# Experts' rows added into the output by accumulating indirect DMAs in a graph-and-experts kernel; heads scaled one step sooner

## The chip, the cores and the metric
The kernel runs on one core of a Trainium2 chip. The core has TensorE (PE, matmuls), VectorE (DVE), ScalarE (ACT), GpSimd (POOL) and SyncE (SP), and 16 DMA engines. The metric is device time in microseconds of one execution. Before the change it is 3138.42 us, the median of 3 runs (3136.26 to 3141.09).

## The reference
The input is x, 6250 nodes of 512 features, and 106,250 edges (src, dst). The layer is

```python
x = x + gnn(layernorm(x), edges)      # 4 heads, softmax over a node's edges, W_out, layernorm
x = x + ffn(layernorm(x))             # shared FFN + two banks of 8 experts, top-1 of each
```

The part that matters here is the second line. For each node the result is the node's row, plus a shared feed-forward row, plus for each of two banks the row of the one expert that the router chose, multiplied by its gate:

```python
y = shared(x2)
y = y + bank(x2, Wr_sp, ..., W2_sp)   # y_e * (gate * keep), e = argmax of 8
y = y + bank(x2, Wr_fq, ..., W2_fq)
return x + y
```

An expert is gelu(row @ W1[e] + b1[e]) @ W2[e] + b2[e], 512 to 256 to 512, in float32.

## The kernel before
The kernel is a sequence of stages (phase), with a barrier of all engines between them. Nodes are worked on in 49 tiles of 128 rows (NT = 49; the last has 106 real rows). The long edge stage (aggregate, until 1937 us of the profile) leaves sums of messages in acc. Three stages follow.

**finish_nodes** (until 2573 us) goes over the 49 tiles in software-pipelined steps: in step s every engine calls its functions in a fixed order, each for tile s minus its lag. For a tile t, VectorE adds up the heads (heads, lag 0), ScalarE scales the four heads (scale_heads, L1451), TensorE turns them (turn_heads, into psTF) and ScalarE copies them (copy_heads); TensorE multiplies by W_out (project, lag 2), VectorE and POOL make statistics, and ScalarE writes the normalised row xl (normalise, lag 3, L1493) and issues its store to xl_d. TensorE turns xl (turn_rows, lag 4, into psXF), the router's logits and the shared FFN follow (up and down of tile t, lag 7 and 8), and VectorE forms z = x + gnn + shared, which SP stores to z_d (store_z). Where a batch of tiles ends (batches of 8, 8, 8, 8, 8, 6, 3), VectorE picks the expert of each node and bank (choose), gives every node a place in the expert's list (place: posf, sci) and the gate (gate), and POOL scatters the node numbers to perm_d, two scatters a tile, with lag 15 (scatter, L1166). The orders that matter, written out by hand:

```python
# TensorE
steps([(7, count_up), (1, turn_heads), (4, turn_rows), (2, project), (4, router), (4 + SH, up), (5, turn_logits), (5 + SH, down)])
# ScalarE
steps([(1, scale_heads), (1, copy_heads), (4, copy_rows), (4, copy_logits), (4 + SH, gelu), (6, exp), (3, normalise)])
```

**experts** (from 2574 us) works on 112 tiles of 128 rows, 56 (ET) for each bank, each of one expert. SP loads 128 node numbers from perm_d (ix), POOL gathers those rows of xl_d (gather, L1574, four buffers), TensorE turns them and multiplies twice, VectorE adds the biases (bias_up, bias_down), ScalarE copies and does GELU, and ScalarE's queue stores y to y_d (store, L1653). Rows of the list that no node fills hold the number 6271, past the 6250 real rows. While the second bank runs, POOL gathers the first bank's rows of 40 node tiles back from y_d (gather_part, L1587), SP loads z (load_part), and VectorE adds gate times row (add_part, L1707). VectorE works out the places in y_d (slot) at the start of the stage.

**combine** (L1726 on) gathers what is left of the first bank for 9 tiles (L1741) and the second bank's rows for all 49 (L1745), adds gate times row on VectorE (L1752, L1757), and SP writes out (L1733, L1735).

Of the kernel before, what the change touches and what calls it, by code (L numbers as in the profile page):

```python
# [6 lines left out]
F32 = mybir.dt.float32  # L7
BF16 = mybir.dt.bfloat16
I32 = mybir.dt.int32
# [28 lines left out]
SUMMED = 40  # L38
# [9 lines left out]
def build(nc, a, out, scratch="Internal", phases=9):  # L48
    with ExitStack() as ctx:
# [87 lines left out]
        gate = sb(ctx, "gate", [P, 2 * NT])  # L137
        posf = sb(ctx, "posf", [P, 2 * NT])
        expert_of = sb(ctx, "expert_of", [P, 2 * NT])
        iota8f = sb(ctx, "iota8f", [P, 2 * NE])  # L140
        base = sb(ctx, "base", [P, 2 * NE])
        rowf = sb(ctx, "rowf", [P, 2, NT])
        slot = sb(ctx, "slot", [P, NT, 2], I32)
# [824 lines left out]
        def finish_nodes():  # L968
# [5 lines left out]
            with ExitStack() as c:  # L974
# [32 lines left out]
                toki = sb(c, "toki", [P, NT], I32)  # L1007
# [17 lines left out]
                part = sb(c, "part", [P, B2])  # L1025
                at = sb(c, "at", [P, XB, B2])
# [60 lines left out]
                with nc.Block() as block:  # L1087
                    @block.sync
                    def _(sp):
# [12 lines left out]
                        sp.dma_start(perm_d.rearrange("(p j) a -> p (j a)", p=P), fill[:]).then_inc(filled, 16)  # L1102
# [28 lines left out]
                    def _(pool):  # L1131
                        nc.gpsimd.iota(iota8[:], [[0, 2], [1, NE]], base=0, channel_multiplier=0).then_inc(gz, 1)
                        nc.gpsimd.iota(prow[:], [[0, 1]], base=0, channel_multiplier=1).then_inc(gz, 1)
                        nc.gpsimd.iota(toki[:], [[P, NT]], base=0, channel_multiplier=1).then_inc(gz, 1)
# [24 lines left out]
                        def scatter(t):  # L1159
                            if t == 0:  # L1160
                                pool.wait_ge(filled, 16)
                            k, first, _ = batch_at(t)
                            if t == first:
                                pool.wait_ge(idx_ready, k + 1)
                            for b in range(2):
                                pool.indirect_dma_start(perm_d, bass.IndirectOffsetOnAxis(ap=sci[:, 2 * t + b:2 * t + b + 1], axis=0),  # L1166
                                                        toki[:, t:t + 1], None, bounds_check=2 * REGION * P - 1,
                                                        oob_is_err=False).then_inc(scattered, 16)
# [4 lines left out]
                    def _(dve):  # L1173
# [92 lines left out]
                        def choose(t):  # L1266
# [26 lines left out]
                            nc.vector.tensor_scalar_add(expert_of[:, pairs], low[:, 0:2 * m], float(NE)).then_inc(oh_ready, 1)  # L1293

                        def place(t):
# [19 lines left out]
                            link(nc.vector.tensor_reduce(gate[:, pairs], ex[:, 0:m].rearrange(banks, b=2), AX_X, ALU.add))  # L1315
                            link(nc.vector.reciprocal(gate[:, pairs], gate[:, pairs]))
                            nc.vector.scalar_tensor_tensor(gate[:, pairs], posf[:, pairs], float(CAP), gate[:, pairs], ALU.is_le, ALU.mult).then_inc(gate_ready, 1)
# [9 lines left out]
                        for b in range(2):  # L1327
                            link(nc.vector.tensor_tensor_scan(ends[:, b], ones[:, 0:NE], nt[:, b * NE:(b + 1) * NE], 0.0, ALU.mult, ALU.add))
                            link(nc.vector.tensor_tensor(base[:, b * NE:(b + 1) * NE], ends[:, b], nt[:, b * NE:(b + 1) * NE], ALU.subtract))
# [15 lines left out]
                    def _(pe):  # L1345
# [77 lines left out]
                        def count_up(t):  # L1423
# [4 lines left out]
                            pe.wait_ge(oh_ready, 2 * k + 1)  # L1428
# [14 lines left out]
                    def _(act):  # L1443
# [53 lines left out]
                        steps([(1, scale_heads), (1, copy_heads), (4, copy_rows), (4, copy_logits), (4 + SH, gelu), (6, exp), (3, normalise)])  # L1497
# [6 lines left out]
        def experts():  # L1504
            S, PR = 4, 4
            UP, HID, DOWN = 1, 2, 3
            TOTAL = 2 * ET
            FIRST, LAST_PART = ET + 8, ET + 8 + SUMMED
            assert LAST_PART < TOTAL
            with ExitStack() as c:  # L1510
                ix = sb(c, "ixH", [P, S], I32)
# [5 lines left out]
                y = sb(c, "yH", [P, 2, D])  # L1517
                same = sb(c, "same", [P, NT, NE])
# [4 lines left out]
                part_y = acc_flat[:, SUMMED * D:(SUMMED + PR) * D].rearrange("p (s d) -> p s d", d=D)  # L1523
                assert (SUMMED + PR) * D <= NE * REC
                ix_in, x_in = sems("ix_inH", S), sems("x_inH", S)
                x_turned, xT_ready, up_summed, h_biased = sem("x_turnedH"), sem("xT_readyH"), sem("up_summedH"), sem("h_biased")
                h_ready, h_turned, hT_ready, down_summed = sem("h_readyH"), sem("h_turned"), sem("hT_readyH"), sem("down_summedH")
                y_ready, y_stored, second_in = sem("y_readyH"), sems("y_storedH", 2), sem("second_in")
                part_y_in, part_z_in, part_ready, slots_ready, slot_steps = (sems("part_y_in", PR), sems("part_z_in", PR), sem("part_ready"),
                                                                             sem("slots_ready"), sem("slot_steps"))  # L1530
# [15 lines left out]
                with nc.Block() as block:  # L1546
                    @block.sync
                    def _(sp):
                        def indices(i):
                            tile = value_of(sp, trow_of, i, 2 * REGION - 1)  # L1550
                            if i >= S:
                                sp.wait_ge(x_in[i % S], 16 * (i // S))
                            sp.dma_start(ix[:, i % S:i % S + 1], perm_d.rearrange("(t p) a -> t p a", p=P)[bass.ds(tile, 1)].rearrange("a p b -> p (a b)")
                                         ).then_inc(ix_in[i % S], 16)
# [4 lines left out]

                        def load_part(i):  # L1560
                            if FIRST <= i < LAST_PART:
                                t = i - FIRST
                                if t == 0:
                                    sp.wait_ge(y_ready, ET)
                                sp.dma_start(sums_z[:, t], z_d[t * P:(t + 1) * P, :]).then_inc(part_z_in[t % PR], 16)
                        steps([(0, indices), (0, load_expert), (0, load_part)])
# [288 lines left out]
```

## Time and profile before
| what | us |
|---|---|
| median of 3 runs | 3138.42 |
| the profiled execution | 3137.08 |
| its span | 3135.4 |
| PE busy | 2439.7 (78%) |
| DVE busy | 2121.9 (68%) |
| POOL busy | 1639.6 (52%) |
| ACT busy | 1194.2 (38%) |

Busy times add up the instructions of one engine; they overlap those of the others. Times in the rows are microseconds from the start of the span. A row of a timeline gives start, duration, engine, line, operation, output and inputs, and in square brackets how long the engine had been idle and what it waited for. An "L" with a number is a line of the kernel before. PEld is TensorE's loading of weights, and a name with q (ACTq, SPq, POOLq) is the engine's queue, which issues DMAs and handles semaphores.

### The profile page before, as it was taken

The page shows a single profiled execution, that of the slowest core. Times are in us where ns is not written, and L with a number is a line of the kernel's source. Part 1 is how long each engine was busy: PE and PEld are TensorE (multiplying, and loading weights), DVE is VectorE, ACT ScalarE, POOL GpSimd, SP SyncE. Part 2 cuts the span into 40 slices and gives each one's busy share as a digit, 9 for nine tenths or more (in the row PEclk, how much of TensorE's full clock was granted, in tenths as well). Part 3 has the DMA queues.
Part 4 walks back from the last instruction along what each step waited for, and adds up shares of the span by engine and source line. Part 5 has one row for each costly group of instructions (what it writes and reads, how often), then busy time and mean ns, then how long its engine had stood idle before and what let it go on. Part 6 is the DMA issues. An engine that isn't in the chain of part 4 may idle for free. (4 is left out here: it accounts for less than half of the span.)

```text
span 3135.4 us, 64162 instructions
## 1 busy us (share of the span) xinstructions
PE 2439.7 (78%) x16259; PEld 1908.0 (61%) x16260; DVE 2121.9 (68%) x5199; ACT 1194.2 (38%) x2827; POOL 1639.6 (52%) x1707
## 2 busy tenths in 40 slices
PE   5984777740488888888888887788989859999980
PEld 2444777740487887778888785355555537666650
DVE  5875667686898888888888886556666553334535
ACT  0113666610355555555555553333333322222210
POOL 4774656530377777777777775113333342224426
PEclk9997999975699999999999999899999979999995
DMA  3545777711277777777777776234455436547849
GB/s 105 135 110 149 205 202 210 203 43 1 69 204 201 200 201 202 201 201 200 202 200 200 201 200 187 90 113 108 109 118 123 97 57 220 183 129 244 257 160 347
DMA packets 319181, 516.31 MB, mean 165 GB/s; under 512 B 143491, under 2 KB 157747, under 8 KB 319058
## 3 DMA queue, kind: packets, MB, share of 16 engines
q0 software_dynamic: 95072, 276.43, 32.0%
q1 hardware_dynamic: 186704, 183.37, 22.9%
q10 hardware_dynamic: 37302, 55.27, 4.8%
q8 instruction: 49, 0.80, 0.1%
q14 instruction: 54, 0.44, 0.0%
HBM read 432.65 MB, written 82.96 MB: 164 GB/s over the span
## 5 line engine op out<-in xcount | busy, mean ns | idle before, releaser
L877 POOL DMA_INDIRECT g<-xp_d,ix x832 | 842.1, 1012 | 255.6 <-issue 209.4
L961 PE MATMUL psO<-g,wh 128*128 x5568 | 720.2, 280 | 0.0
L961 PEld LDWEIGHTS psO<-g,wh 128*128 128x128 f32 x5568 | 682.8, 197 | 0.0
L957 PE MATMUL psO<-first,onehot 128*128 128x134 f32 x1856 | 320.7, 296 | 186.2 <-ACT first L943 175.3
L943 ACT ACTIVATE first<-g,first 128x128 f32 x928 | 319.9, 392 | 328.7 <-SPq L859 326.3
L939 ACT ACTIVATE wh<-onehot,d 128x128 f32<-128x128 f32 x928 | 316.5, 388 | 203.7 <-issue 102.9
L957 PEld LDWEIGHTS psO<-first,onehot 128*128 128x128 f32 x1856 | 255.4, 197 | 224.0 <-ACT first L943 205.3
L615 PE MATMUL psV<-t,loT 128*128 128x196 bf16 x2088 | 265.2, 260 | 88.4 <-DVE acc L587 67.4
L908 DVE TENSOR_TENSOR wh<-onehot,d 128x512 f32<-128x512 f32 x464 | 321.0, 692 | 16.0
L550 POOL DMA_INDIRECT gs<-as_d,ixC x232 | 222.5, 959 | 157.3 <-DMA ixC<-srcE 92.4
L925 DVE TENSOR_TENSOR acc<-acc,psO 128x263 f32 x464 | 196.3, 423 | 133.8 <-PE psO L961 117.9
L615 PEld LDWEIGHTS psV<-t,loT 128*128 128x128 bf16 x2088 | 194.7, 101 | 96.3 <-DVE hiT L581 78.4
L1574 POOL DMA_INDIRECT acc<-xl_d,ixH x112 | 106.4, 950 | 240.4 <-PE psTH L1600 198.8
L906 DVE TENSOR_TENSOR onehot<-nodef,d 128x256 f32<-128x256 f32 x464 | 197.6, 426 | 17.5
L1381 PE MATMUL psYF<-woT,rT 128*128 128x512 f32 x392 | 193.4, 638 | 0.0
L926 DVE TENSOR_TENSOR acc<-acc,psO 128x258 f32 x464 | 193.1, 416 | 0.0
L366 PE MATMUL psX<-wc,xT 128*128 128x512 f32 x392 | 181.6, 607 | 0.0
L616 PE MATMUL psV<-other,hiT 128*128 128x196 bf16 x696 | 178.9, 257 | 0.0
L1228 DVE BATCH_NORM_STATS2 stF<-psYF 128x6 f32<-128x512 f32 x49 | 34.2, 699 | 209.8 <-PE psYF L1381 209.8
L587 DVE TENSOR_REDUCE acc<-psV 128x392 f32 (+1 forms) x348 | 170.8, 553 | 2.8 <-PE psV L616 1.9
L1643 ACT COPY xTH<-psTH 128x512 f32<-128x512 f32 x112 | 65.7, 586 | 277.1 <-DVE yH L1700 240.0
L1150 POOL TENSOR_TENSOR rstdF<-veF,halfneg 128x1 f32<-128x1 f32 x49 | 29.6, 604 | 219.9 <-DVE veF L1232 219.8
(290 smaller groups left out, 4071.5 us busy)
## 6 DMA issues: line engine op xcount, KB each, us to landing
x10E<-dlb_d SPq DMA_DIRECT2D x58, 512.0 KB
y_d<-yH ACTq DMA_DIRECT2D x112, 256.0 KB, 2.7
lob<-lob_d SPq DMA_DIRECT2D x58, 384.0 KB
hib<-hib_d SPq DMA_DIRECT2D x58, 384.0 KB
g<-xp_d,ix POOLq DMA_INDIRECT x832, 3.8
xp_d<-xp ACTq DMA_DIRECT2D x49, 258.0 KB, 4.3
xpF<-xp_d SPq DMA_DIRECT2D x49, 258.0 KB
xl_d<-xlF ACTq DMA_DIRECT2D x49, 256.0 KB, 2.0
```

The costliest lines, as they stand in the source:

```text
L550: pool.indirect_dma_start(gs[:, s, k], None, as_d, bass.IndirectOffsetOnAxis(ap=ix[:, s, k:k + 1], axis=0)).then_inc(gathered[s], 16)
L615: nc.tensor.matmul(to, loT[:, s, v * P:(v + 1) * P], t3[:, :, part, 0:H], start=(part == 0), stop=False)
L877: pool.indirect_dma_start(g[:, s, k].rearrange("p h o -> p (h o)"), None, xp_d, bass.IndirectOffsetOnAxis(ap=ix[:, s, k:k + 1], axis=0)).t ...
L906: nc.vector.tensor_tensor(onehot[:, w], nodes, d4[:, w, :, 0:1].to_broadcast([P, UT, P]), ALU.is_equal).then_inc(onehot_ready, 1)
L908: nc.vector.tensor_tensor(wh[:, w, :, 0:2], onehot[:, w].unsqueeze(2).to_broadcast([P, UT, 2, P]), d4[:, w, :, 1:3].unsqueeze(3).to_broadc ...
L925: nc.vector.tensor_tensor(here[:, 0:CA], here[:, 0:CA], psO[:, s % 4, 0, 0:CA], ALU.add).then_inc(added, 1)
L926: nc.vector.tensor_tensor(here[:, CA:AW], here[:, CA:AW], psO[:, s % 4, 1, 0:AW - CA], ALU.add).then_inc(added, 1)
L939: nc.scalar.activation(wh[:, w, k, 2], onehot[:, w, k], ACT.Copy, scale=d4[:, w, k, 3:4]).then_inc(heads_act, 1)
L943: nc.scalar.activation(first[:, w, k, 0:HD], g[:, bass.ds(slot_of, 1), k, 0, 0:HD].rearrange("p a o -> p (a o)"), ACT.Copy, scale=first[:, ...
L957: nc.tensor.matmul(psO[:, s % 4, 0, 0:HD + 6], onehot[:, w, k], first[:, w, k], start=(k == 0), stop=(k == UT - 1))
L961: last = nc.tensor.matmul(psO[:, s % 4, bank, at:at + HD + 1], wh[:, w, k, h - 1], g[:, bass.ds(slot_of, 1), k, h].rearrange("p a o -> p ( ...
L1381: last = nc.tensor.matmul(psY[:, t % 2], rT[:, t % 2, k * P:(k + 1) * P], woT[:, k], start=False, stop=(k == KD - 1))
```

## The change
The stage combine is gone, and with it y_d, z_d, slot, base, expert_of and everything that gathers rows back. In the finishing stage z is stored straight to out. The list perm_d has two words in a row, the node number and the gate; the scatter writes both, and so waits for the gate as well. In the experts' stage the list's tiles are held in 16 buffers in place of 4, ScalarE multiplies y by the gate in place of issuing its store (scale, one step later than store was), and POOL, 7 steps behind its gather, issues an indirect DMA that adds the 128 rows of y into out (add_rows); rows beyond the last node are dropped by its bounds check. Before the first addition of the second bank POOL waits until all of the first have landed. y has four buffers in place of two, and bias_down waits until the addition that used its buffer has landed. Apart from that, ScalarE scales the heads of tile s at the end of step s, before normalise, where it scaled those of tile s-1 at the start.

```diff
-        steps([(1, scale_heads), (1, copy_heads), (4, copy_rows), (4, copy_logits), (4 + SH, gelu), (6, exp), (3, normalise)])
+        steps([(1, copy_heads), (4, copy_rows), (4, copy_logits), (4 + SH, gelu), (6, exp), (0, scale_heads), (3, normalise)])
...
-    sp.dma_start(perm_d.rearrange("(p j) a -> p (j a)", p=P), fill[:]).then_inc(filled, 16)
+    for b in range(2):
+        sp.dma_start(perm_d[b * REGION * P:(b + 1) * REGION * P, :].rearrange("(p j) a -> p (j a)", p=P), fill[:]).then_inc(filled, 16)
...
-    sp.dma_start(z_d[t * P:(t + 1) * P, :], xin[:, t % Z]).then_inc(z_stored[t % Z], 16)
+    sp.dma_start(out[t * P:(t + 1) * P, :], xin[:, t % Z]).then_inc(z_stored[t % Z], 16)
...
     if t == first:
         pool.wait_ge(idx_ready, k + 1)
+        pool.wait_ge(gate_ready, k + 1)
...
-            if i >= S:
-                sp.wait_ge(x_in[i % S], 16 * (i // S))
+            if i >= IX:
+                sp.wait_ge(y_added[i % YS], 16 * ((i - IX) // YS + 1))
...
+    def add_rows(i):
+        if i == ET:
+            for k in range(YS):
+                pool.wait_ge(y_added[k], 16 * ((ET - 1 - k) // YS + 1))
+        pool.wait_ge(y_scaled, i + 1)
+        pool.indirect_dma_start(out, bass.IndirectOffsetOnAxis(ap=ix[:, i % IX, 0:1], axis=0), y[:, i % YS], None,
+                                bounds_check=N - 1, oob_is_err=False, compute_op=ALU.add).then_inc(y_added[i % YS], 16)
-    steps([(0, gather), (0, gather_part)])
+    steps([(0, gather), (OUT, add_rows)])
...
-    def store(i):
+    def scale(i):
         act.wait_ge(y_ready, i + 1)
-        act.dma_start(y_d[i * P:(i + 1) * P, :], y[:, i % 2]).then_inc(y_stored[i % 2], 16)
-    steps([(0, copy_rows), (UP, gelu), (DOWN, store)])
+        act.wait_ge(ix_in[i % IX], 16 * (i // IX + 1))
+        nc.scalar.activation(y[:, i % YS], y[:, i % YS], ACT.Copy, scale=share_of[:, i % IX:i % IX + 1]).then_inc(y_scaled, 1)
+    steps([(0, copy_rows), (UP, gelu), (DOWN + 1, scale)])
...
-            if i >= 2:
-                dve.wait_ge(y_stored[i % 2], 16 * (i // 2))
+            if i >= YS:
+                dve.wait_ge(y_added[i % YS], 16 * (i // YS))
...
-    steps([(UP, bias_up), (HID, copy_hidden), (DOWN, bias_down), (UP, add_part)])
+    steps([(UP, bias_up), (HID, copy_hidden), (DOWN, bias_down)])
...
-        phase(combine)
```

## Rows read from the trace of the kernel before
**Rows 1.** The page, its first line.
```profile
span 3135.4 us, 64162 instructions
```
**Rows 2.** Busy times in three stretches: stretch, its length, engines, TensorE's clock, DMA share, GB/s.
```profile
2100.00:2500.00 400.00, 360.23 (x1638) 205.47 (x1637) 241.09 (x600) 149.23 (x360) 133.06 (x173) 0.98 0.49 111
...
2700.00:2800.00 100.00, 100.00 (x441) 69.51 (x440) 34.88 (x73) 24.66 (x49) 23.61 (x25) 1.00 0.45 139
...
3060.00:3136.00 76.00, 0.00 (x0) 0.00 (x0) 42.28 (x58) 0.00 (x0) 50.40 (x48) 0.50 0.93 342
```
**Rows 3.** Waits from 1975 to 2515 us: total, times, longest.
```profile
PE psTF L1363 <- ACT xpF L1451: 57.8, 46, 4.6
```
**Rows 4.** Timeline, one step of the finishing stage.
```profile
2497.79 0.63 ACT L1477 ACTIVATE hsT<-psUF,bs 128x128 f32<-128x128 f32 x2 [1.73 <-PE psUF L1402]
...
2497.84 1.98 PE L1420 MATMUL psDF<-ws,hsT 128*128 128x512 f32 x4
...
2498.31 0.81 ACT L1493 ACTIVATE xlF<-xinF,nmrF,rstdF 128x512 f32<-128x512 f32 x1
...
2499.52 1.28 ACT L1451 ACTIVATE xpF<-xpF,rsum 128x128 f32<-128x128 f32 x4 [0.40 <-ACT xlF L1493]
...
2500.85 0.66 PE L1363 MATMUL psTF<-ident,xpF 128*128 128x128 f32 x4 [1.02 <-ACT xpF L1451]
...
2501.35 0.60 PE L1363 MATMUL psXF<-ident,xlF 128*128 128x128 f32 x4
```
**Rows 5.** Timeline, the first step that has no heads left.
```profile
2508.89 0.63 ACT L1477 ACTIVATE hsT<-psUF,bs 128x128 f32<-128x128 f32 x2 [1.73 <-PE psUF L1402]
...
2509.41 0.81 ACT L1493 ACTIVATE xlF<-xinF,nmrF,rstdF 128x512 f32<-128x512 f32 x1
...
2510.34 0.14 PEld L1363 LDWEIGHTS psXF<-ident,xlF 128*128 128x128 f32 x1 [0.24 <-ACT xlF L1493]
2510.77 0.60 PE L1363 MATMUL psXF<-ident,xlF 128*128 128x128 f32 x4
```
**Rows 6.** Timeline of the end: last y of the experts, last sum of combine.
```profile
3043.24 0.69 DVE L1700 TENSOR_TENSOR yH<-psDH,rec_fq 128x512 f32<-128x512 f32 x1 [1.02 <-PE psDH L1632]
...
3130.44 0.75 DVE L1757 SCALAR_TENSOR_TENSOR acc<-rec_fq,gate,acc 128x512 f32<-128x512 f32 x1 [0.29 <-DMA rec_fq<-y_d,slot]
```
**Rows 7.** Timeline, one tile of the experts' first bank.
```profile
2703.24 0.60 PE L1600 MATMUL psTH<-ident,acc 128*128 128x128 f32 x4
...
2704.59 0.94 POOL L1574 DMA_INDIRECT acc<-xl_d,ixH  x1 [3.16 <-PE psTH L1600]
2704.70 0.59 ACT L1643 COPY xTH<-psTH 128x512 f32<-128x512 f32 x1 [2.21 <-DVE yH L1700]
...
2707.66 0.69 DVE L1700 TENSOR_TENSOR yH<-psDH,acc 128x512 f32<-128x512 f32 x1 [1.18 <-PE psDH L1632]
```
**Rows 8.** Landing of DMAs on y_d (min/median/max), and of combine's gathers (median, last).
```profile
DMA to landing us min/median/max: 2.0/4.1/8.0
...
rec_fq<-y_d,slot POOLq DMA_INDIRECT x48, 6.4
```
**Rows 9.** POOL's drains at the end of finish_nodes (L1087) and of combine (L1726), ns.
```profile
L1087 POOLq DRAIN  x1: 8068/8068/8068, 2564.6 to 2564.6; - x1
...
L1726 POOLq DRAIN  x1: 24172/24172/24172, 3108.6 to 3108.6; - x1
```
**Rows 10.** DMA queues from 2700 to 2800 us, then q1 from 2600 to 2700: packets, MB, share.
```profile
q0 software_dynamic: 2000, 6.56, 23.5%
q10 hardware_dynamic: 3549, 6.48, 16.9%
q1 hardware_dynamic: 3937, 0.76, 4.5%
...
q1 hardware_dynamic: 10533, 9.30, 28.8%
```
**Rows 11.** Timeline, the fill of perm_d at the start of finish_nodes.
```profile
1946.80 0.47 SPq L1102 DMA_DIRECT2D perm_d<-fill  x1
```

More of the change, by code:

```diff
@@ L1025, in finish_nodes @@
                 part = sb(c, "part", [P, B2])
+                share = sb(c, "share", [P, XB * 2])
                 at = sb(c, "at", [P, XB, B2])
@@ L1314, in place @@
                             dve.wait_ge(ex_ready, k + 1)
-                            link(nc.vector.tensor_reduce(gate[:, pairs], ex[:, 0:m].rearrange(banks, b=2), AX_X, ALU.add))
-                            link(nc.vector.reciprocal(gate[:, pairs], gate[:, pairs]))
-                            nc.vector.scalar_tensor_tensor(gate[:, pairs], posf[:, pairs], float(CAP), gate[:, pairs], ALU.is_le, ALU.mult).then_inc(gate_ready, 1)
+                            link(nc.vector.tensor_reduce(share[:, 0:2 * m], ex[:, 0:m].rearrange(banks, b=2), AX_X, ALU.add))
+                            link(nc.vector.reciprocal(share[:, 0:2 * m], share[:, 0:2 * m]))
+                            nc.vector.scalar_tensor_tensor(gate[:, pairs], posf[:, pairs], float(CAP), share[:, 0:2 * m], ALU.is_le, ALU.mult).then_inc(gate_ready, 1)
                             dve.wait_ge(gate_ready, k + 1)
@@ L1516, in experts @@
                 hT = sb(c, "hT", [P, 2, FF])
-                y = sb(c, "yH", [P, 2, D])
-                same = sb(c, "same", [P, NT, NE])
+                y = sb(c, "yH", [P, YS, D])
                 psT = ps(c, "psTH", [P, 2, D])
@@ L1558, in load_expert @@
                                 load_weights(sp, "fq", i // S - 2, second_in)
[L1560 to L1566, printed above, removed]
+                        steps([(0, indices), (0, load_expert)])
                     @block.gpsimd
@@ L1570, in gather @@
                         def gather(i):
[L1571 removed]
+                            pool.wait_ge(ix_in[i % IX], 16 * (i // IX + 1))
                             if i >= S:
                                 pool.wait_ge(x_turned, i - S + 1)
[L1574 removed]
+                            pool.indirect_dma_start(xr[:, i % S], None, xl_d, bass.IndirectOffsetOnAxis(ap=ix[:, i % IX, 0:1], axis=0)
                                                     ).then_inc(x_in[i % S], 16)
[L1577 to L1589 removed]
+                        def add_rows(i):
[6 more added lines that the diff above has]
+                        steps([(0, gather), (OUT, add_rows)])
+                        for k in range(YS):
+                            pool.wait_ge(y_added[k], 16 * ((TOTAL - 1 - k) // YS + 1))
                     @block.tensor
@@ L1798, in build @@
             xl_d = dram("xl_d", [NP, D])
-            z_d = dram("z_d", [NP, D])
-            y_d = dram("y_d", [2 * ET * P, D])
-            perm_d = dram("perm_d", [2 * REGION * P, 1], I32)
+            perm_d = dram("perm_d", [2 * REGION * P, 2], I32)
             with sums:
```

130 lines of the change are left out of this document (19 added, 111 removed).

## The prediction
> **What bounds the kernel now.** I read the page first: a span of 3135.4 us, with 1.7 us around it to the profiled execution's 3137.1 [rows 1]. The change touches only what follows the edge stage, so next comes the table of engine busy times by stretch [rows 2]. Three stretches behave differently. From 2100 to 2500 us (the finishing stage, finish_nodes) TensorE is busy 360 of 400 us. From 2600 to 3040 us (experts) TensorE is busy all the time: 441 matmuls in 100 us, 18 for a tile (4 turns of rows, 8 up, 2 turns of hidden, 4 down), so 4.08 us for a tile, and 112 tiles. From 3060 to 3136 us (combine) TensorE does nothing and the DMA engines are 93% busy. So each stage has a bound of its own, and a share of the whole span says nothing of what the change is worth.
>
> In the finishing stage the list of waits says what TensorE's idle time is for: 57.8 us in 46 waits of the first turn (psTF, turn_heads) for ScalarE's scaled heads [rows 3]. One step in order of time shows why [rows 4]. ScalarE does GELU from 2497.79, normalise from 2498.31, issues the store of xl, scales four heads from 2499.52 to 2500.80, and only then does TensorE start turn_heads at 2500.85, though its last block (down) was through by then. The following turn (psXF, turn_rows) starts at 2501.35. The steps repeat with 11.1 us each, to a hundredth where no batch ends.
>
> **Edit 1: heads scaled a step sooner.** scale_heads goes from the head of ScalarE's step to the place before normalise, with lag 0 in place of 1. It issues no DMA; what it is moved past is ScalarE's normalise and the issue of the xl store, nothing of SP or POOL. Its operands are ready: VectorE is a step ahead (heads(t), lag 0, is done some 10 us before). New times, from the start G of the GELU pair. Scaling starts where normalise did, G+0.52, and lasts 1.28, to G+1.80; the four pieces of 0.39 start 0.30 apart, so normalise can start at G+1.71 and ends, with its 0.81, at G+2.52 [rows 4]. turn_heads needs the heads at G+1.80 and TensorE's own queue. How soon that is free, a later step shows, in which no heads are left and turn_rows stands right behind down: its weights load at G+1.45 and the matmul runs at G+1.88, which is 0.12 behind the end of normalise [rows 5] for the load. So turn_heads runs at G+1.88, free of waits, and its 0.50 us leave TensorE free at G+2.38. turn_rows must wait for the moved normalise: G+2.52 and 0.12, so G+2.64. Before it ran at G+3.56 [rows 4]. **The gain is 0.92 us a step, not the whole wait**, as normalise is now the late one. project, next in TensorE's queue, reads the copy made a step before, so copy_heads (now behind the issue of the xl store) has a step to spare. 46 steps have both turns (the 46 waits): 42 us. Ends: 0.83 if the scaling doesn't overlap normalise at all (38 us); 1.18 if the wait for normalise vanished too (54 us). Steps that end a batch have ScalarE's two table loads and Exp ahead; there the same two pieces swap, with the same gain. What trails this stage (POOL's last scatters, VectorE's expert tables) starts from its last steps and moves along.
>
> **Edit 2: combine goes.** Removed are the 40 partial gathers, loads and sums on POOL, SP and VectorE within the experts, all beside a TensorE with no idle time, so worth 0; VectorE's twelve slot operations at the start (done before its first tile comes, 0); and the stage behind. The last y is ready at 3043.93, and combine's last sum ends at 3131.19 [rows 6]. In their place the last tile gets: a scaling on ScalarE, 0.81 as normalise of the same 512 columns [rows 4], the issue on POOL, 0.94 [rows 7], the landing, and the end of the stage. Landing: gathers and stores of y_d took 2.0 to 8.0 us, gathers in the crowded combine 6.4 in the median [rows 8]; I take 6, as this one reads and writes DRAM. Then POOL's drain: it took 8.07 us at the end of the finishing stage, after POOL had waited for all scatters, while behind combine it ended beside SP's work, off the path [rows 9]. With it on the path the cost is 0 to 8.1; I take 4. End: 3043.9+0.8+1.0+6+4 = 3055.7, and 0.8 us of barrier behind it, an estimate (at most the 2.6 us from the drain's end, 3132.8, to the span's end [rows 1, 9]), so 3056.5. **Saved: 78.9 us**, between 72.5 (8.0 and 8.1) and 85 (4 and 0, the landing seldom being under 4).
>
> **Edit 3: 112 accumulating DMAs.** None is in the trace, so its price is bounded. *On POOL* it shares the queue with the gather, which takes 0.94 and 0.30 to the next [rows 7]. Nearest row: the same again, 2.5 of 4.08 us; hidden up to an issue of 2.8 us. *On the DMA engines* a tile has 16 x 4.08 = 65.3 engine-us. In a stretch without weights the gather's queue takes 23.5% for 24.5 tiles, 15.3 engine-us each; the y store 16.9%, 11.0; the indices 4.5%, 2.9 [rows 10]. An addition moves a store's bytes and reads the rows it adds to: between 11 (reading hidden) and 26 (gather plus store), far under the 47 that are free. I take 26, and 0 us on the path. What hides it is TensorE; without that cover every engine-us over 47 costs 1/16 us a tile. *Its latency*: add_rows(i-4) is issued 2.8 us after the start of TensorE's step i (turn 0.6, gather, issue), and bias_down(i), which waits for its buffer, comes 3 steps and 4.4 us after that start [rows 7], 16.6 us. So a landing of up to 13.8 us is free. The wait at i = ET stands in POOL's queue ahead of add_rows(ET) and the gathers of later tiles; the last addition was issued a step before, and gathers run three tiles (12 us) ahead of TensorE, of which landing takes 4, so 6 us there cost nothing. The scaling, 0.81 on a ScalarE that idles 2.2 us before each copy [rows 7], is hidden too, and takes the place of store, which held up copy_rows.
>
> The Trainium skill (Collectives: The Full Stack, "Why ReduceScatter is half of AllGather") says that an add in the DMA engines passes two source addresses, so twice the read descriptors, and runs at about half a copy's rate. Twice the gather would be 30.6 engine-us, an estimate by that rule; with weights loading (28.8% less the 4.5% of the indices, 15.9 engine-us a tile [rows 10]) a tile would ask for 65 of 65.3: full during the first 30 tiles, at a cost of some us, and hidden afterwards, so the sum stays.
>
> **Small things.** perm_d's rows are twice as long: a second fill of 0.47 us to issue ahead of the node loads [rows 11], +0.5. Scatters wait for gate_ready too, a few short VectorE operations after idx_ready, in a queue that comes to a batch a step later: 0. SP now leads by about 11 tiles in place of 4, so weights come sooner and two experts' sets go out beside the first gathers: 0 to +4, taken as 0; 16 indices at once save the first index waits, 0 to -2.
>
> **Sum.** 3137.1 - 42 - 78.9 + 0.5 = 3016.7 for the profiled execution; the median of the runs is 1.3 above that one, so **3018 us**. Own range of this case: 3137.1-54-85-2+1.3 = 2997 to 3137.1-38-72.5+4.5+1.3 = 3032.
>
> **The rivals.**
> 1. *The rows are added one after another (slower than before).* If an engine finishes a read-modify-write of a row before the next, the additions set the pace. Place: the experts' 112 tiles, seen as VectorE's bias_down waiting for y_added. With c engine-us a row a tile takes (18.2 + 128 c)/16. It leaves TensorE's cover at c = 0.37, and eats the 121 us saved at 4.08 + 121/112 = 5.16 us a tile, c = 0.50. With c = 1 it is 9.1 us a tile, +566 us, about 3580 us. For it: the smallest landing of any DMA on y_d is 2.0 us [rows 8], so a row done alone is no 0.1 us. Against it: plain rows of 2 KB cost 15.3/128 = 0.12 us in a gather. Chance 0.11.
> 2. *POOL becomes the bound.* If describing an addition costs twice that of a gather or more, over 2.8 us: at 4 us a tile takes 5.2, +129 us, 3147. For it: two operands per row. Against: gathers and scatters of 128 rows cost the same. Chance 0.04, half of it within 0.2% or slower.
> 3. *The step doesn't shrink.* If turn_rows waits for something later than I see, or normalise comes 1.28 us later, only combine is saved: 3137.1-78.9+0.5+1.3 = 3060. For it: ScalarE's work on the path is the same amount, only its order changes; against: rows 5 show that TensorE follows directly when only normalise is ahead. Chance 0.10.
> 4. *Some contention*: additions of 4.1 to 4.6 us a tile in part of the stage, or latency over 13.8 us, 20 to 60 us lost, 3038 to 3078. Chance 0.12.
>
> **How the numbers follow.** My forecast (2997 to 3032) has 0.63. Two in ten may be left out: the range goes from 2997 to 3066, which holds rival 3 with its spread and two thirds of rival 4. A measurement of this kernel tells about 0.2%, 6 us, from no change. Slower: rival 1 and a part of 2, 0.12; within 0.2%: 0.02; faster: 0.86.
>
> **What would show it.** Edit 1: steps of 10.2 us, TensorE's wait of the first turn gone and a short one (some 0.2 us) of the second turn for ScalarE's normalise. Edit 2: no instruction after the experts, the last addition issued 2 us behind the last y, the end some 11 us later. Edit 3: TensorE still at 441 matmuls in 100 us; the software queue's share under 70%; VectorE's yH not waiting for DMA. I am wrong if VectorE waits for y_added in every tile, if POOL's indirect DMA is over 2.8 us, or if the finishing stage keeps 11.1 us a step.

## The result, and the profile after

The changed kernel takes **2993.38 us** (median of 4 runs, 2991.04 to 2995.77) against 3138.91 us (4 runs, 3136.26 to 3141.09): ratio **0.9534**, 95% interval 0.9523 to 0.9545, so 145.5 us less. The forecast was 3018 us with a range from 2997; the time is 25 us under the one and 4 under the other. The profiled execution took 2995.77 us, 1.7 of it around the span, as before.

The page of the changed kernel, its first line, the shares of the engines and the software queue:
```profile
span 2994.1 us, 64128 instructions
...
PE 2435.0 (81%) x16259; PEld 1905.6 (64%) x16260; DVE 2045.5 (68%) x5080; ACT 1257.4 (42%) x2939; POOL 1724.1 (58%) x1721
...
q0 software_dynamic: 103360, 276.41, 37.3%
```
Busy times by stretch, columns as in [rows 2]: the middle of the finishing stage, the experts, and what is left behind the last y.
```profile
2100.00:2500.00 400.00, 385.82 (x1818) 221.82 (x1816) 263.43 (x663) 156.22 (x382) 160.44 (x203) 1.00 0.42 117
2700.00:2800.00 100.00, 100.00 (x441) 69.50 (x440) 35.02 (x73) 39.26 (x73) 62.80 (x49) 1.00 0.61 112
2986.00:2994.00 8.00, 0.00 (x0) 0.00 (x0) 0.62 (x1) 0.72 (x1) 3.14 (x3) 0.65 0.03 0
```
TensorE is busy for 386 of the 400 us where it was 360, and its mean clock went from 0.98 to 1.00. The experts keep 441 matmuls in 100 us, with POOL busy 62.80 in place of 23.61. The 76 us without TensorE are 8.

**Where the time went.** The barriers between the stages cut both spans (a stage begins when the engines pass the barrier ahead of it):

| part of the span, us | before | after | difference | forecast |
|---|---|---|---|---|
| up to the finishing stage (not changed) | 1937.2 | 1943.9 | +6.7 | 0 |
| finishing stage | 635.6 | 572.9 | -62.7 | -42 + 0.5 |
| of it: first to last turn_heads, 48 steps | 536.5 | 477.7 | -58.8 | -42 |
| experts and all that follows | 562.6 | 477.3 | -85.3 | -78.9 |
| span | 3135.4 | 2994.1 | -141.3 | -120.4 |

The first line is a difference between executions: in the traces of this study that barrier is passed between 1926.1 and 1943.9 us, whatever kernel it is. So the two stages gave 27.6 us more than forecast, and this hid 6.7 of it in the profiled pair.

**One step of the finishing stage**, answering [rows 4], from the timeline of the changed kernel (start, duration, engine and line, operation, idle time before it and its releaser):
```profile
2290.17 0.62 ACT L1476 ACTIVATE hsT<-psUF,bs 128x128 f32<-128x128 f32 x2 [1.73 <-PE psUF L1401]
...
2290.69 1.27 ACT L1450 ACTIVATE xpF<-xpF,rsum 128x128 f32<-128x128 f32 x4
...
2291.86 0.81 ACT L1492 ACTIVATE xlF<-xinF,nmrF,rstdF 128x512 f32<-128x512 f32 x1
...
2292.05 0.62 PE L1362 MATMUL psTF<-ident,xpF 128*128 128x128 f32 x4
...
2292.71 0.42 PEld L1362 LDWEIGHTS psXF<-ident,xlF 128*128 128x128 f32 x4 [0.29 <-ACT xlF L1492]
2292.72 0.66 PE L1362 MATMUL psXF<-ident,xlF 128*128 128x128 f32 x4
```
With G = 2290.17 the scaling starts at G+0.52, normalise at G+1.69, turn_heads at G+1.88, turn_rows at G+2.55. Forecast were 0.52, 1.71, 1.88 and 2.64: the hand-over from normalise took 0.05 in place of 0.12. The list of waits from 1975 to 2480 us, answering [rows 3]:
```profile
PEld psTF L1362 <- ACT xpF L1450: 29.4, 41, 1.8
...
PEld psXF L1362 <- ACT xlF L1492: 16.0, 48, 2.7
...
PE psDF L1432 <- DVE ys L1260: 6.4, 6, 1.1
PE psTF L1362 <- ACT xpF L1450: 6.0, 4, 1.7
```
The first row is large and costs nothing: it is the weight load (PEld) that waits, and it does so while the matmuls of down still run. The matmul's own wait fell from 57.8 us in 46 to 6.0 in 4. To see what each step gained, subtract the starts of successive turn_heads:

| step to tile | before, us | after, us | gained |
|---|---|---|---|
| 3 to 8, six steps together | 66.88 | 53.89 | 12.99 |
| 13 (ends a batch; the same at 21, 29, 37, 45) | 12.72 | 11.75 | 0.97 |
| 14 (the step behind it; 22, 30, 38, 46) | 12.69 | 10.17 | **2.52** |
| 9 to 48, the other 30 (tile 28 apart: 11.37, 10.14, 1.23) | 11.10 | 10.14 | 0.955 |

The last row is the forecast's gain (0.92). The third is not: the step behind a batch's end gained 2.5 us, and it is the timeline's busy table that says why. Tiles 7 and 8, then 21 and 22, in the kernel before (columns as in [rows 2]):
```profile
2015.12:2027.82 12.70, 9.76 (x43) 5.60 (x43) 6.68 (x17) 5.31 (x11) 1.94 (x4) 0.87 0.19 62
2027.82:2040.61 12.79, 11.77 (x46) 6.33 (x47) 5.78 (x15) 3.93 (x10) 1.39 (x3) 0.87 0.54 176
2177.00:2189.72 12.72, 10.56 (x55) 6.17 (x55) 10.21 (x28) 5.53 (x12) 4.85 (x7) 1.00 0.54 85
2189.72:2202.41 12.69, 11.67 (x46) 6.63 (x47) 7.14 (x22) 5.31 (x11) 2.47 (x4) 0.87 0.64 82
```
and tiles 21 and 22 in the changed kernel:
```profile
2156.91:2168.67 11.76, 10.60 (x56) 6.07 (x56) 10.05 (x28) 5.41 (x13) 4.36 (x7) 1.00 0.42 90
2168.67:2178.83 10.16, 10.11 (x52) 5.75 (x49) 7.12 (x23) 5.12 (x12) 3.01 (x4) 1.00 0.34 105
```
Before, TensorE stood idle for 2.16 us of tile 21's step, the batch's last, and in the next one it did no more work than in any plain step, yet was busy 1.6 us longer: its granted clock was 0.87 there, between full speed (2.4 GHz) and the level of 1.2 GHz. After, it stands idle for 1.16 us and the clock stays at 1.00. This holds for all of them: 0.87 in the step behind each of the five batch ends before, 1.00 after; and tiles 7 and 8 had 0.87 before, and 1.00 after. In the first steps the clock is less steady: in this trace of the changed kernel tile 6 still has 0.82, and another trace of it (changed_again, below) has a low clock at tile 8.

**The early steps.** Before, tile 3's scaling stood in ScalarE's queue behind the first normalise, which waits for POOL:
```profile
1980.30 0.81 ACT L1493 ACTIVATE xlF<-xinF,nmrF,rstdF 128x512 f32<-128x512 f32 x1 [5.35 <-POOL nmrF L1156]
...
1982.88 1.11 PE L1363 MATMUL psTF<-ident,xpF 128*128 128x128 f32 x4 [4.60 <-ACT xpF L1451]
```
After, it is ahead of it, and TensorE waits in turn_rows in its place:
```profile
1984.06 0.60 PE L1362 MATMUL psTF<-ident,xpF 128*128 128x128 f32 x4
...
1986.26 0.81 ACT L1492 ACTIVATE xlF<-xinF,nmrF,rstdF 128x512 f32<-128x512 f32 x1 [2.91 <-POOL nmrF L1156]
...
1987.13 0.66 PE L1362 MATMUL psXF<-ident,xlF 128*128 128x128 f32 x4 [2.46 <-ACT xlF L1492]
```
That is so for tile 3. In the four steps behind it TensorE still waits 1.4 to 1.7 us for the scaling, the 6.0 us in 4 of the list above.

**The additions**, from the groups of POOL between 2560 us and the end (count, busy, mean ns, idle before):
```profile
L1568 POOL DMA_INDIRECT out_x<-yH,ixH x107 | 167.7, 1567 | 136.1 <-PE psTH L1583 123.3 <-ACT yH L1637 7.1 <-issue 5.7
L1560 POOL DMA_INDIRECT acc<-xl_d,ixH x99 | 97.4, 984 | 30.2 <-issue 30.2
```
and the DMA queue and median landing from 2700 to 2800 us, answering [rows 10], then the queue from 2800 to 2900 us:
```profile
q0 software_dynamic: 5467, 11.04, 58.3%
...
out_x<-yH,ixH POOLq DMA_INDIRECT x25, 4.8
...
q0 software_dynamic: 5420, 12.44, 69.8%
```
An addition holds POOL for 1.57 us, a gather for 0.98, together 2.6 of the 4.10 us of a tile. From 2700 to 2800 us the queue takes 0.583 x 1600 / 24.5 = 38.1 engine-us a tile; less the gather's 15.3 that is 22.8 for an addition. That stretch is a light one: a gather moves all 128 rows, but an addition drops the rows that no node fills, and only 11.04 MB were moved there. From 2800 to 2900 us, with 12.44 MB, it is 0.698 x 1600 / 24.5 = 45.6, so **30.3 for an addition** of a nearly full tile. Over the whole stage the trace holds 12,500 packets of 2 KB in this queue, one for each node and bank, of 0.25 us each. The gathers' are 7168 of 4 KB, two rows in each, of 0.21 us, so 0.10 us a row. Each addition lands in 4.8 us in the median, 9.3 at most.

**The end**, answering [rows 6]: the last y, its scaling, the last two additions on POOL.
```profile
2985.93 0.69 DVE L1664 TENSOR_TENSOR yH<-psDH,rec_fq 128x512 f32<-128x512 f32 x1 [1.02 <-PE psDH L1615]
2986.66 0.72 ACT L1637 ACTIVATE yH<-yH,ixH 128x512 f32<-128x512 f32 x1 [0.99 <-DVE yH L1664]
2987.26 1.54 POOL L1568 DMA_INDIRECT out_x<-yH,ixH  x1 [1.21 <-issue]
2989.11 1.54 POOL L1568 DMA_INDIRECT out_x<-yH,ixH  x1 [0.30 <-issue]
```
POOL's queue behind them, and its drain ([rows 9]), from the listing of the stage's last line:
```profile
L1539 POOLq COMPARE_BRANCH  x1: 41/41/41, 2991.9 to 2991.9; - x1
L1539 POOLq DRAIN  x1: 1192/1192/1192, 2992.1 to 2992.1; - x1
```

### The profile page after: what moved, and what is told of

Same layout as the page of the kernel before. It is cut to its first block and busy times, and to the rows that moved or that the text cites. A ratio compares the mean times of both kernels' runs of the same rounds, so it can differ in the third digit from the quotient of the medians.

```text
span 2994.1 us, 64128 instructions
## 1 busy us (share of the span) xinstructions
PE 2435.0 (81%) x16259; PEld 1905.6 (64%) x16260; DVE 2045.5 (68%) x5080; ACT 1257.4 (42%) x2939; POOL 1724.1 (58%) x1721
## 5 line engine op out<-in xcount | busy, mean ns | idle before, releaser
L918 DVE TENSOR_TENSOR acc<-acc,psO 128x263 f32 x464 | 196.2, 423 | 135.6 <-PE psO L954 120.4
L1568 POOL DMA_INDIRECT out_x<-yH,ixH x112 | 175.6, 1568 | 147.6 <-PE psTH L1583 134.8
L1380 PE MATMUL psYF<-woT,rT 128*128 128x512 f32 x392 | 186.6, 620 | 0.0
L328 POOL TENSOR_TENSOR prod<-xp,att 128x512 f32<-128x512 f32 x98 | 114.2, 1187 | 44.4 <-DVE xp L268 44.4
L628 ACT ACTIVATE x10E<-x10E,nepcol 128x2048 bf16<-128x2048 bf16 x58 | 116.0, 2001 | 55.1 <-DMA x10E<-dlb_d 51.9
```

The source lines that it names most:

```text
L918: nc.vector.tensor_tensor(here[:, 0:CA], here[:, 0:CA], psO[:, s % 4, 0, 0:CA], ALU.add).then_inc(added, 1)
```

## The experiments

Each theory's numbers stand in the texts on record; stage and step lengths below are read as in the tables above. order_only, adds_only, scale_early and scale_early_exp_last ran on one chip, against 3124.46 us for the kernel before there (7 runs, 3116.26 to 3128.08). long_exp, no_exp, plain_write and one_at_a_time ran once each on another, against one execution of 3134.34 us.

**The two parts alone.** order_only is the kernel before with the new order of ScalarE's steps:
```diff
-steps([(1, scale_heads), (1, copy_heads), (4, copy_rows), (4, copy_logits), (4 + SH, gelu), (6, exp), (3, normalise)])
+steps([(1, copy_heads), (4, copy_rows), (4, copy_logits), (4 + SH, gelu), (6, exp), (0, scale_heads), (3, normalise)])
```


> The kernel before with edit 1 alone: ScalarE scales the heads of tile s at the end of step s, ahead of normalise; combine, y_d and the additions stay as they were. Theory A (edit 1 is worth more than its plain steps: the list of turn_heads' starts in the two traces gives 58.7 us between the first and the last tile's turn, of them 12.4 in the first eight steps, 28.7 in 30 plain steps and 17.6 in the five pairs of steps around a batch's end): 59 to 63 us saved, about 3078. Rival B (my forecast's price, 0.92 us in 46 steps, holds for this edit, and the rest comes from the stage's lighter bookkeeping and its stores in the other edit): 42 us saved, about 3097.

Measured: 3071.59 us (3063.63 to 3074.34), ratio 0.983, interval 0.9809 to 0.9852: 53 us less. Its 48 steps take 477.5 us and its finishing stage 577.3; the experts and combine stay at 562.0. The order alone therefore brings 58.3 us in the trace, not 42. The time of the runs, with 46 to 60 us by the interval, lies above rival B's 42 and at or under the lower end of theory A's 59 to 63.

adds_only is the changed kernel with the old order:
```diff
-steps([(1, copy_heads), (4, copy_rows), (4, copy_logits), (4 + SH, gelu), (6, exp), (0, scale_heads), (3, normalise)])
+steps([(1, scale_heads), (1, copy_heads), (4, copy_rows), (4, copy_logits), (4 + SH, gelu), (6, exp), (3, normalise)])
```


> The changed kernel with ScalarE's old order in the finishing stage: the additions and the missing combine alone. Theory A: 84 us from the end and 1 from the start of the experts, so 85 us saved, about 3054, and the finishing stage's steps at 11.1 us with pairs of 12.7 around a batch's end. Rival B: 103 us saved, about 3036, with steps shorter than those of the kernel before.

Measured: 3036.59 us (3035.57 to 3037.84), ratio 0.9725, interval 0.9709 to 0.9741: 88 us less. Experts and the rest take 478.7 us, so 84 less than before. 53 and 88 make 141 of the 145.5: the parts add up within the noise. Its steps are 11.10 us, as before, but **the step behind tile 13, a batch's last, keeps its clock** (first row), and so does tile 8; at tiles 21 and 22 (the other two rows), and at the three batch ends behind them, all is as in the kernel before:
```profile
2087.44:2098.54 11.10, 10.07 (x47) 5.75 (x47) 7.14 (x22) 5.22 (x11) 1.09 (x2) 1.00 0.31 99
2165.10:2177.84 12.74, 10.56 (x55) 6.17 (x56) 10.11 (x27) 5.53 (x12) 4.85 (x7) 1.00 0.39 84
2177.84:2190.53 12.69, 11.67 (x47) 6.55 (x47) 7.14 (x22) 5.32 (x11) 2.47 (x4) 0.87 0.47 82
```
The same code behind the same wait: 11.10 us at a clock of 1.00 and 12.69 at 0.87. The lower clock is 1.6 us, and it doesn't come each time.

**A longer batch end.** If idle time of TensorE brings the clock down, more of it must do so more surely. In long_exp five more Exp are done at each batch's end:
```diff
+for r in range(5):
+    nc.scalar.activation(ex[:, 0:m], dif[:, 0:m], ACT.Exp).then_inc(again, 1)
+    act.wait_ge(again, 5 * k + r + 1)
 nc.scalar.activation(ex[:, 0:m], dif[:, 0:m], ACT.Exp).then_inc(ex_ready, 1)
```


> The changed kernel with Exp repeated five more times at a batch's end, each waiting for the one before, about 2 us more on ScalarE ahead of the heads. Theory A (in the kernel before, TensorE's idle time at a batch's end was long enough for the granted clock to drop, 0.87 over the step behind it, and the changed kernel's is not): the step with the batch's end grows from 11.75 to about 13.8, and the step behind it grows too, from 10.17 to 11.5 or more, with a granted clock under 0.95, though no work is added there. Rival (the second long step of the kernel before was ScalarE's reload of the GELU table): the step behind stays at 10.2 us.

Measured: 3012.48 us, one execution (3134.34 for the kernel before beside it). Tiles 13 and 14, then 21 and 22:
```profile
2069.68:2083.13 13.45, 10.75 (x57) 6.12 (x56) 11.57 (x34) 6.94 (x18) 2.69 (x5) 1.00 0.59 199
2083.13:2094.94 11.81, 11.76 (x47) 6.36 (x47) 5.57 (x16) 5.14 (x12) 0.58 (x1) 0.86 0.25 76
2155.80:2169.24 13.44, 10.74 (x57) 6.11 (x56) 11.58 (x34) 6.93 (x18) 5.80 (x8) 1.00 0.41 95
2169.24:2182.59 13.35, 13.32 (x46) 7.02 (x47) 5.57 (x16) 5.24 (x12) 1.57 (x2) 0.74 0.37 64
```
The batch's last step has 2.7 us of idle time and is 1.7 us longer; and the step behind it, to whose code nothing was added, takes 11.8 or 13.4 us in place of 10.17, with the clock at 0.86 or 0.74. All five batch ends after tile 12 show it. So idle time that was added in one step slows the step behind it. How much varies: 11.8 or 11.9 us three times, and 13.4 and 13.5 once each, behind the same idle time.

**What makes the batch's last step long?** One theory was the Exp and its table loads at the head of ScalarE's step. no_exp replaces Exp by Copy, so its gates are not the softmax:
```diff
-nc.scalar.activation(ex[:, 0:m], dif[:, 0:m], ACT.Exp).then_inc(ex_ready, 1)
+nc.scalar.activation(ex[:, 0:m], dif[:, 0:m], ACT.Copy).then_inc(ex_ready, 1)
```


> The changed kernel with the router's Exp replaced by a Copy (so the gates are not softmax values): no ScalarE table load is needed around a batch's end. Theory A (the table load ahead of the heads makes the long step): every step between the 9th and the last takes 10.14 us but for some 0.3 of the activation, 5 x 1.3 to 1.6 = 6 to 8 us less in the finishing stage. Rival (VectorE's choosing makes it): steps of 11.75 us remain.

Measured: 2983.44 us. The batch's last step keeps its 11.75 us; the next falls from 10.17 to 9.89. So the theory fell, save for 0.3 us. In the changed kernel, what TensorE waits for there is VectorE:
```profile
2168.33 0.22 PE L1432 MATMUL psDF<-ohb,triub 128*128 128x128 bf16 x1 [1.11 <-DVE ys L1260]
```
count_up is the head of TensorE's step and writes the same buffer as down (psD), so it must wait until VectorE's ys has read down's result out of it. The other thing it needs, the batch's one-hot rows, VectorE had ready 8 us before.

**A better order.** With normalise now the late one, the scaling can go sooner still. scale_early puts it behind copy_rows, ahead of GELU:
```diff
-steps([(1, copy_heads), (4, copy_rows), (4, copy_logits), (4 + SH, gelu), (6, exp), (0, scale_heads), (3, normalise)])
+steps([(1, copy_heads), (4, copy_rows), (0, scale_heads), (4, copy_logits), (4 + SH, gelu), (6, exp), (3, normalise)])
```


> The changed kernel with ScalarE's scaling moved further, to stand behind copy_rows, where ScalarE idles 4.1 us before copy_logits; normalise then starts right behind GELU. Theory: what is late in a step of the changed kernel is normalise, 1.2 us behind GELU's end because the scaling stands ahead of it; without it TensorE works without a wait, and a plain step takes the 9.42 us of a step without heads and 0.5 us for turn_heads, 9.9 in place of 10.14: 0.2 us in 40 steps, 8 to 11 us saved against the changed kernel, about 2984. Rival: TensorE's own queue sets the step already, 0 to 2 us saved.

Measured: **2960.91 us** (2959.25 to 2962.06), ratio **0.9482**, interval 0.9466 to 0.9497. A plain step is 9.85 us, as expected. The finishing stage takes 554.0 us, 18.9 less than the changed kernel's, where 8 to 11 were expected: 11.5 come from tiles 9 to 48, 6.3 from the first eight steps, again those that a constant per step doesn't describe. (The times themselves, 2960.91 and 2993.38 us, are of two chips; in their traces 15.6 of the difference lie ahead of the stage.)

scale_early_exp_last also moves exp behind normalise:
```diff
-... (4 + SH, gelu), (6, exp), (0, scale_heads), (3, normalise)])
+... (0, scale_heads), (4, copy_logits), (4 + SH, gelu), (3, normalise), (6, exp)])
```


> As the run before, and with the router's Exp (and the table load ahead of it) moved behind normalise in ScalarE's step. Theory: the long step that a batch's end still has (11.75 against 10.14 us) is the table load and Exp standing ahead of what TensorE waits for; behind normalise they are hidden, so the pairs cost nothing: 1.6 us in each of 6 batches that end within the stage, 8 to 10 us less than the run before, about 2975. Rival: the long step is VectorE's choosing and count_up's wait for psDF, 0 to 3 us less.

Measured: 2959.59 us (2958.41 to 2959.91), ratio 0.9478, interval 0.9462 to 0.9494. The batch's last step stays at 11.46 us as in scale_early, and the 8 to 10 us that were expected didn't come: a second time, Exp isn't what it waits for.

**count_up moved back.** On a third chip the changed kernel was run again, beside a version that takes the order above and lets TensorE do both turns before count_up:
```diff
-steps([(7, count_up), (1, turn_heads), (4, turn_rows), (2, project), ...
+steps([(1, turn_heads), (4, turn_rows), (7, count_up), (2, project), ...
```


> The changed kernel, unaltered, as the partner of the two runs beside it on this chip: 0.953 of the kernel before, and in the finishing stage no step but a batch's own over 10.2 us.

> The kernel with the scaling early and Exp last, and with count_up in TensorE's step moved from the first place to stand behind the two turns. Theory (the long step at a batch's end is count_up waiting 1.1 us for VectorE to read the bank of the last down, and its 0.5 us of matmuls): behind the turns the wait is hidden and the work is left, so a batch's step falls from 11.46 to about 10.4; 5 to 7 us less than with the scaling early alone, 23 to 26 us less than the changed kernel. Rival (VectorE is still choosing then, and TensorE waits as long): 11.4 stays.

> As the run before, but with Exp and its table load ahead of normalise again. Theory: without count_up's wait in front the table load is what is late at a batch's end, and a batch's step takes 1 to 1.5 us more than in the run before, about 11.5; it showed nothing earlier only because count_up's wait covered it. Rival: the place of Exp never matters, the step is as in the run before.

Measured, with 3136.59 us (9 runs, 3128.70 to 3143.33) for the kernel before: changed_again 2992.31 us (2991.14 to 3003.61), ratio 0.9548, interval 0.9529 to 0.9568, so the first result stands; count_later 2975.52 us (2969.94 to 2979.91), ratio 0.9484, interval 0.9467 to 0.9501. That is 16.8 us less than changed_again, where 23 to 26 were expected.

One expectation of changed_again missed: that no step but a batch's own takes over 10.2 us. Tile 8, the second row, took 13.3 at a granted clock of 0.74, behind a step with 1.76 us of idle time; in the first trace the same step took 10.18 at 1.00, behind the same idle time:
```profile
2006.94:2017.08 10.14, 8.38 (x43) 5.05 (x43) 7.39 (x17) 5.10 (x12) 1.39 (x3) 1.00 0.26 78
2017.08:2030.40 13.32, 13.32 (x46) 7.01 (x47) 5.16 (x14) 3.95 (x11) 1.39 (x3) 0.74 0.51 169
```
So the changed kernel isn't free of the low clock in its first steps; at all five later batch ends it has 1.00 again.

In count_later count_up's wait fell from 1.11 to 0.23 us:
```profile
2157.86 0.22 PE L1432 MATMUL psDF<-ohb,triub 128*128 128x128 bf16 x1 [0.23 <-DVE ys L1260]
```
A batch's pair of steps takes 9.85 + 10.57 = 20.42 us against 11.46 + 9.89 = 21.35. Over five pairs this is 4.7 us, and the 48 steps do fall from 459.6 to 454.7; but the stage is 553.4 against 553.7 us, as the stretches before the first turn and behind the last are 2.2 and 2.3 us longer. The first of these may be chance (no_exp and long_exp, with the changed kernel's orders there, have it too); the second stays open (count_later_exp_first has it too). count_later_exp_first, the same with exp ahead of normalise, took 2970.35 us in one execution, with 0.37 us more for a pair, not the 1 to 1.5 that were expected. Neither ratio can be told from scale_early's, which has fewer edits.

**What an addition costs.** plain_write drops the addition; the experts' rows overwrite those of out, and their sum is missing:
```diff
-bounds_check=N - 1, oob_is_err=False, compute_op=ALU.add).then_inc(y_added[i % YS], 16)
+bounds_check=N - 1, oob_is_err=False).then_inc(y_added[i % YS], 16)
```


> The changed kernel with the indirect DMAs into out writing the rows and not adding them (out then holds the last bank's row alone). It prices the addition by itself. Theory: the addition reads out's rows as well, so without it the software queue's share from 2700 to 2800 us falls from 58% to about 40% (gather and a plain write), and POOL's instruction from 1.57 us to about 1.0, that of a gather; TensorE sets the pace in both, so the time stays within 3 us of the changed kernel.

Measured: 2982.41 us, one execution. POOL's group:
```profile
L1568 POOL DMA_INDIRECT out_x<-yH,ixH x104 | 104.4, 1004 | 189.9 <-PE psTH L1583 173.4 <-ACT yH L1637 10.5 <-issue 6.0
```
and the queue and landing from 2700 to 2800 us:
```profile
q0 software_dynamic: 3887, 10.90, 34.0%
...
out_x<-yH,ixH POOLq DMA_INDIRECT x25, 2.7
...
q0 software_dynamic: 3920, 12.62, 38.2%
```
The last row is from 2800 to 2900 us. The share from 2700 to 2800 us is 34.0% where about 40% was expected. So the addition itself costs 0.56 us of POOL, 2.1 us of landing and, in the stretch of nearly full tiles, (0.698 - 0.382) x 1600 / 24.5 = 20.6 engine-us a tile, on top of 9.6 for a plain write. On the path it costs next to nothing: from barrier to barrier the experts' stage takes 475.4 us without it, 476.6 and 477.4 with it in the two traces of the changed kernel. The rest of what this run is faster by lies ahead of the experts, where nothing was changed.

**One addition after the other.** one_at_a_time lets POOL wait for the landing of each addition before it issues the next:
```diff
+elif i:
+    pool.wait_ge(y_added[(i - 1) % YS], 16 * ((i - 1) // YS + 1))
 pool.wait_ge(y_scaled, i + 1)
```


> The changed kernel with POOL waiting in every tile until the addition of the tile before has landed. Theory A (an addition lands 4.8 us after its issue, and was issued a tile of 4.1 us before, behind 2.8 us of other POOL work): the wait costs POOL about 2 us a tile but POOL keeps to TensorE's pace, 0 to 5 us slower than the changed kernel. Rival C (the additions live from overlapping one another): a tile takes 1.0+0.3+4.8 = 6.1 us, 112 tiles 2 us longer each, 225 us slower.

Measured: **3170.70 us**, one execution, slower than the kernel before (3134.34). The experts' stage takes 662.6 us, 186 more: near rival C's 225, and far from theory A's 0 to 5. From 2700 to 2800 us:
```profile
2700.00:2800.00 100.00, 82.80 (x324) 52.46 (x321) 25.36 (x53) 29.05 (x54) 44.81 (x36) 0.97 0.52 92
```
324 matmuls are 18 tiles, 5.6 us each. The list of waits from 2560 to 3160 us shows how the wait comes to TensorE, by way of the gathers that are queued behind it on POOL:
```profile
POOL out_x L1570 <- DMA out_x<-yH,ixH: 285.4, 96, 6.8
...
PEld psTH L1585 <- DMA acc<-xl_d,ixH: 187.1, 92, 5.9
...
DVE yH L1666 <- DMA out_x<-yH,ixH: 73.4, 31, 5.4
```
So the next addition must be issued before the last has landed, and in the changed kernel it is: an addition lands 4.8 us behind its issue, and the next is issued after 4.10. What the additions are worth hangs on that: all of combine's gain and more is lost without it. The Trainium skill (DMA: Bandwidth & Descriptors, "Two DMAs through the same engine are not ordered") says that only a completed semaphore orders two DMAs, not their place in a queue. No run here has two additions to one row without that order. Two additions to one row need that order only across the two banks, since within a bank a node stands once; the changed kernel pays it once, at tile ET, and this run shows the price of paying it at each tile.

## Why the prediction missed, step by step

- **What bounds each stage**: right. Each part was won in its own stage, and the experts, with TensorE at 441 matmuls in 100 us, took on 112 additions for nothing.
- **Edit 1, a plain step**: right. 0.955 us for 0.92, with each start of the timeline within 0.09 us; turn_rows waits for normalise, as said.
- **Edit 1, the number of steps at one gain: this is the step that failed.** "46 steps have both turns (the 46 waits): 42 us", and batch ends "with the same gain". The 48 steps gave 58.8 us, 16.5 more. Five steps behind a batch's end gave 1.57 us each beyond the constant, 7.9 together: TensorE ran at a granted clock of 0.87 there before, and at 1.00 after. I had read the 12.69 us as work of the batch; adds_only has the same code at both clocks, and long_exp brings the slow step back. The sentence that steps repeat with 11.1 us "where no batch ends" was wrong in the trace at hand: no batch ends in the steps of 12.69, nor at tile 28, of 11.37. The first eight steps gave 12.4 for 5.5, so 6.9 more. 3.3 of these are tiles 7 and 8 (2.56 and 2.61 gained, less 0.955 each), which had the low clock before. The rest is the balance of tiles 1 to 6, 7.2 where four steps at 0.92 make 3.7. Tile 3, in which the scaling had stood behind a normalise that waits for POOL, gained 4.8; tile 5 gained 2.6, of which 1.4 are again the clock (0.84 before and 1.00 after); tile 6 gained 0.9; and tiles 1, 2 and 4 took 1.0 longer. The remaining 1.7 are 0.955 for 0.92 and 0.3 at tile 28. The row that should have warned me was in my own table: the mean clock of 0.98 in [rows 2], in a stretch where TensorE never rests longer than a few us. And the wait's total, 57.8 us [rows 3], was the nearer estimate, though by accident: it holds the early waits of up to 4.6 us.
- **The rest of the finishing stage**: 3.9 us more were saved before the first and behind the last turn (99.1 us before, 95.2 after). Behind the last turn it is 71.9 before and 71.8 in order_only, and 68.0 to 69.7 in the nine traces that have the additions and count_up in its old place: so this part, 2 to 4 us, comes with the additions' edits (no z_d, other scatters, other buffers), and which of them wasn't tried. Ahead of the first turn it is 27.2 and 27.9 without them, and with them 25.6 to 25.9 in seven traces and 27.7 to 28.2 in four, so that part isn't shown.
- **Edit 2**: right in kind; 85.3 us for 78.9. From the last y to the end it takes 7.5 us in place of 12.6. Scaling 0.76 (0.81 forecast); 1.73 until POOL is through with the addition before, which I had left out; then 2.8 from the issue to the end of POOL's wait, where I took 1.0 + 6 and had thought less than 4 of landing unlikely; 0.2 to the drain, and a drain of 1.19 for 4; 0.8 of barrier, as estimated. I had priced the last landing by gathers in a crowded stage [rows 8]; here the DMA engines are at 0.03 of their time. The other 1.3 us passed before the last y.
- **Edit 3**: right, with other sizes. POOL's issue took 1.57 us where I took 0.94 (free up to 2.8); 30.3 engine-us for a nearly full tile where I took 26 (47 were free); landing 4.8 us, at most 9.3 (free up to 13.8); bias_down never waits for y_added. The queue's share, to be under 70%, was 69.8% from 2800 to 2900 us, and 70.3% in changed_again, at no cost to TensorE. An addition of a nearly full tile takes 2.0 times a gather, and 3.1 times a plain indirect write. By the rule that was weighed (the Trainium skill, Collectives: The Full Stack, "Why ReduceScatter is half of AllGather") an addition would take twice a gather, 30.6 engine-us, an estimate: the trace agrees there. Counted by the packets, where rows that are dropped have no part, a row's addition takes 0.25 us to a gathered row's 0.10, 2.4 times as long. While weights load, from 2550 to 2650 us, all queues together take 0.90 of the engines' time, and TensorE is still busy for 100 of 100 us.
- **The rivals**: none came. A row's addition takes 0.25 engine-us, where the first rival left TensorE's cover only at 0.37. The experts' period is 4.10 us, so neither the additions nor POOL set it, and the steps did shrink. one_at_a_time shows a neighbour of the first rival: with whole tiles added one after the other, the change is slower than the kernel before.
- **The range**: its low end put 1.18 us to each of 46 steps and 85 to combine, and had no term for a clock that a shorter idle time gives back. The two stages gave 148.0 us; its best case was 54 + 85 + 2 = 141. That the time came out only 4 us below the range is in part luck: the 6.7 us that passed ahead of the two stages hid as much of the miss.

## What to carry to other kernels

Before multiplying a gain per step by a count, list the lengths of all steps: where some differ, look at the granted clock of the long ones, as a step may be slow only because TensorE stood idle in the one before, and taking that idle time away can then be worth more than itself. A combining stage behind a stage that one engine fills can be replaced by additions in the DMA engines, whose price (POOL's issue, engine time, landing) is hidden as long as each may be issued before the last has landed; order them only where two can meet in one row. After an order in a queue is improved, read which operation is late now, and move that: the same move half a step further took another 18.9 us off the stage.

## What I had not expected of the hardware

- An indirect accumulating DMA of 128 rows of 2 KB costs POOL 1.57 us (1.00 without the addition, 0.98 for a gather) and, where nearly all rows are real, 30.3 engine-us (9.6 without, 15.3 for a gather), and lands in 4.8 us (2.7 without). Where the bounds check drops more of the rows it costs less engine time: 22.8.
- POOL's drain at a stage's end took 1.19 us behind the additions (1.20 in plain_write) and 8.07 us behind the finishing stage's scatters, the same in every trace here. Its cause was not looked into; at 8 us on the path, it is the next thing to look at.
- At the batch ends the granted clock was 0.87 for a step (1.6 us) after a step with 2.2 us of idle time in nine of ten cases (before, adds_only) and 1.00 in one; after 1.2 us it stayed at 1.00, after 2.7 us it was 0.86 or 0.74. Idle time in one step alone doesn't settle it: in the first steps, behind 1.76 us, tile 8 had 1.00 in one trace of the changed kernel and 0.74 in the other.
